# Attention tower of eight images: background matmuls one to a group, projection from head 3 on, reciprocal on 32 rows, search in a loop

**Trace summary.** How to read it: one execution, slowest core, us unless ns; L and a number is a source line. 1 busy time by engine, 2 the same in 40 slices (tenths; PEclk the granted TensorE clock), 3 DMA queues, 4 the chain that set the end, 5 groups by cost and what they waited for, 6 DMA issues and landing times.

```text
span 5090.9 us, 119898 instructions
## 1 busy us (share of the span) xinstructions
PE 4723.0 (93%) x42756; PEld 2310.9 (45%) x42756; DVE 1300.5 (26%) x2985; ACT 4596.2 (90%) x5018; POOL 45.6 (1%) x76
## 2 busy tenths in 40 slices
PE   3899999999999999999999999999999999999993
PEld 2444444444444444444444444444444444444442
DVE  6104001432114321152212421233211432001125
ACT  0899999999899998999999999999989999899991
POOL 0000000000000000000000000000000000000000
PEclk7999999999999999999999999999999999999996
DMA  4333332342332432332332342433332342332212
GB/s 141 69 57 83 55 49 56 68 109 40 62 74 72 94 53 54 62 86 78 55 74 53 81 93 40 82 61 87 71 60 55 64 115 37 62 61 44 58 29 66
DMA packets 132338, 344.87 MB, mean 68 GB/s; under 512 B 21709, under 2 KB 93848, under 8 KB 118424
## 3 DMA queue, kind: packets, MB, share of 16 engines
q1 hardware_dynamic: 131760, 336.83, 31.8%
HBM read 218.87 MB, written 117.87 MB: 66 GB/s over the span
## 4 chain that ended last, share of the span: by engine, by line
PE 67%; ACT 22%; issue 7%; DVE 3%; ACTq 1%; DMA 1%; SPq 0%; DVEq 0%
PE PO L989 31%; PE S L966 27%; ACT E L555 21%; PE PO L887 2%; PE PO L880 1%; PE PO L925 1%; PE PO L875 1%; PE PO L904 1%; PE PO L878 1%; PE PO L911 1%; DVE DX L728 0%; ACTq L553 0%; ACTq L548 0%; DVE XN L623 0%; DMA QA<-shift_scratch 0%
## 5 line engine op out<-in xcount | busy, mean ns | idle before, releaser
L555 ACT ACTIVATE E<-S 128x1008 f32<-128x1008 f32 x4992 | 4590.0, 1046 | 384.3 <-PE S L966 332.1
L989 PE MATMUL PO<-E,VX 128*32 128x393 f32 (+4 forms) x27136 | 2508.1, 486 | 24.6 <-issue 20.9
L966 PE MATMUL S<-QA,KA 50*128 50x504 f32 (+28 forms) x13120 | 1995.9, 390 | 201.8 <-ACT E L555 96.0
L966 PEld LDWEIGHTS S<-QA,KA 50*128 50x128 f32 x13120 | 1229.4, 185 | 1137.6 <-ACT E L555 819.5
L989 PEld LDWEIGHTS PO<-E,VX 128*32 128x32 f32 x27136 | 767.6, 109 | 1092.5 <-issue 508.0
L790 DVE COPY OB<-PO 128x393 f32<-128x393 f32 x128 | 72.8, 569 | 1343.9 <-PE PO L989 1343.9
L887 PE MATMUL PO<-XNT,WQK 128*128 128x224 f32 x448 | 149.9, 425 | 31.4 <-DVE QB L679 30.8
L679 DVE TENSOR_SCALAR QB<-PO,BQK 128x448 f32<-128x448 f32 (+1 forms) x112 | 76.6, 684 | 349.2 <-PE PO L887 346.1
L728 DVE RECIPROCAL DX<-DX 128x3138 f32<-128x3138 f32 x8 | 158.1, 19765 | 15.3 <-DMA DX<-o_scratch 15.3
L887 PEld LDWEIGHTS PO<-XNT,WQK 128*128 128x128 f32 x448 | 73.3, 201 | 137.8 <-issue 96.7
L751 DVE TENSOR_TENSOR VRES<-PO,H 128x512 f32<-128x512 f32 (+1 forms) x56 | 35.4, 632 | 324.2 <-PE PO L904 324.2
(11 more groups left out here) (80 smaller groups left out, 1172.3 us busy)
## 6 DMA issues: line engine op xcount, KB each, us to landing
QA<-qk_scratch SPq DMA_DIRECT2D x384, 196.1 KB
KA<-qk_scratch SPq DMA_DIRECT2D x384, 196.1 KB
qk_scratch<-PARTS SPq DMA_DIRECT2D x96, 448.0 KB, 3.0
o_scratch<-OB SPq DMA_DIRECT2D x128, 196.5 KB, 2.0
v_scratch<-VRES SPq DMA_DIRECT2D x32, 400.0 KB, 3.1
VH<-v_scratch SPq DMA_DIRECT2D x64, 200.0 KB, 3.0
DX<-o_scratch SPq DMA_DIRECT2D x48, 196.5 KB
PARTS<-o_scratch SPq DMA_DIRECT2D x48, 196.5 KB
```

Source lines behind the costliest of these rows:

```text
L555: nc.scalar.activation(E[:, at:at + UW].rearrange("p (n w) -> p n w", w=BW), S[u % SLOTS][:, :, 0:BW], ACT.Exp, scale=SCALE).then_inc(prob ...
L966: last = nc.tensor.matmul(S[u % SLOTS][0:r, n, at:at + w], KA[par][rows_, kt * P:kt * P + r].bitcast(F32R), QA[par][rows_, q0:q0 + w].bitc ...
L989: last = nc.tensor.matmul(PO[half][32 * j:32 * j + 32, to:to + c1 - c0], VX[par][0:r, kt, :], E[0:r, c0 % EW:c0 % EW + c1 - c0], start=kt ...
```

**Old kernel.**

| | before |
|---|---|
| median of 3 runs | 5090.42 us (5085.23 to 5090.98) |
| profiled execution, own time | 5092.65 us |
| its span in the profile | 5090.9 us |
| TensorE matmuls (PE) busy | 4723.0 us, 93% |
| ScalarE (ACT) busy | 4596.2 us, 90% |
| VectorE (DVE) busy | 1300.5 us, 26% |
| ScalarE's exponentials, idle before them | 384.3 us, of which 332.1 us until a score matmul |
| score matmuls, idle before them | 201.8 us |
| chain of waits, by engine | PE 67%, ACT 22%, issue 7%, DVE 3% |
| mean granted TensorE clock | 0.973 |

**Task.**

```python
h = patch_embed(x, W, b); h = concat(cls_tok, cls, h)              # (8, 3138, 128)
q, k, v = split_heads(layernorm(h) @ Wqkv.T + bqkv)                # 8 heads of 16
q, k = rope(q), rope(k)
attn = softmax(einsum('bhqd,bhkd->bhqk', q, k) * 16 ** -0.5)
h = h + einsum('bhqk,bhkd->bhqd', attn, v).merge_heads() @ Wproj.T + bproj
z = layernorm(h)
scores = softmax(mean(z, axis=1) @ Wg + bg)                        # one of 16 experts an image
h = h + gate * (z @ We[argmax] + be[argmax])
```

**Change tried.** A piece's background work is issued as parts, one behind a group: one matmul of a 128-token tile (embed, value, project, expert), two transposes (turn), or half a chunk (query, key). A piece of four tiles takes four groups. Projection begins in head 3, and the layout of the pieces over groups is a table. The sums are loaded as 32 rows of 786, inverted there, stored, and loaded again replicated over the 16 channels of a head. The residual and its bias are added ahead of the product with the inverse. The search's tiles run in a loop on TensorE, with a copied tile, and stand at group 0 of head 5. The diff, cut:

```diff
-SLOT_GROUPS = (1, 3, 5, 7, 9, 14, 16, 18, 20, 22)
-A_AT = {h: dict(zip(SLOT_GROUPS[:NG], range(NG * h, NG * h + NG))) for h in range(5)}
-C_AT = {5: dict(zip(SLOT_GROUPS[4:], range(0, 6))),
-        6: dict(zip(SLOT_GROUPS[:1] + SLOT_GROUPS[3:], range(6, 2 * NG))),
-        7: dict(zip(SLOT_GROUPS[:1] + SLOT_GROUPS[2:], range(2 * NG, NCP)))}
-MAXIMA_AT = (5, 2)
...
+def parts_of(kind, g):
+    n = GROUPS[g][1]
+    return {"turn": -(-n // 2), "query": 2, "key": 2, "route": 1, "gate": 1}.get(kind, n)
+def lay(*runs):
+    at = {}
+    for pieces, first, last, head, group in runs:
+        for i in range(first, last):
+            for part in range(parts_of(*pieces[i])):
+                at.setdefault(head, {})[group] = i, part
+                group += 1
+        assert group <= (SECOND if group - 1 < SECOND else GPH)
+    return at
+A_AT = lay((A_PIECES, 0, 3, 0, 1), (A_PIECES, 3, 6, 0, 14), (A_PIECES, 6, 7, 1, 1),
+           (A_PIECES, 7, 10, 1, 6), (A_PIECES, 10, 15, 1, 14),
+           (A_PIECES, 15, 18, 2, 1), (A_PIECES, 18, 21, 2, 14),
+           (A_PIECES, 21, 27, 3, 1), (A_PIECES, 27, 28, 3, 22),
+           (A_PIECES, 28, 32, 4, 5), (A_PIECES, 32, 35, 4, 18))
+C_AT = lay((C_PIECES, 0, 2, 3, 14), (C_PIECES, 2, 3, 4, 1), (C_PIECES, 3, 4, 4, 14), (C_PIECES, 4, 7, 5, 1),
+           (C_PIECES, 7, 13, 5, 14), (C_PIECES, 13, 14, 6, 1), (C_PIECES, 14, 15, 6, 3), (C_PIECES, 15, 17, 6, 8),
+           (C_PIECES, 17, 20, 6, 14), (C_PIECES, 20, 23, 7, 1))
...
+MAXIMA_AT = (5, 0)
+ROUTE_HEAD, LOGITS_AT = 6, 21
...
-        QM, KM = VRES[0:KR, 0:N], XNT[0:KR, :]
         PARTS = sb("PARTS", [C, PARTS_, N])
-        NUM = PARTS[:, 0, :]
+        QM, KM = PARTS[0:KR, 0, :], PARTS[0:KR, 1, :]
...
-            def load_sums(c, i, tile, arrived, g, u):
+            def load_sums(c, turn, g=None, u=0):
+                for half in range(2):
+                    wait_apart(sp, o_stored[half], 16 * HEADS * turn + 16, passed)
+                for h in range(HEADS):
+                    paced(g, u + PACE * h)
+                    sp.dma_start(SUMS[4 * h:4 * h + 4, :], o_img[c, h, :, 1, 0, :]).then_inc(sums_in, 16)
+            def store_inverse(c, turn):
+                wait_apart(sp, inverted, turn + 1, passed)
+                sp.dma_start(r_s[c].rearrange("h j w -> (h j) w"), SUMS[:]).then_inc(inverse_stored, 16)
+            def load_den(c, turn, g=None, u=0):
+                wait_apart(sp, inverse_stored, 16 * turn + 16, passed)
                 for half in range(2):
                     for j in range(4):
                         q = HALF * half + JW * j
                         w = min(J_WIDTHS[j], N - q)
                         paced(g, u + PACE * (4 * half + j))
-                        sp.dma_start(tile[:, q:q + w],
-                                     o_img[c, :, j, i, :, JW * half:JW * half + w]).then_inc(arrived, 16)
-            def load_den(c, turn, g=None, u=0):
+                        sp.dma_start(DEN[:, q:q + w],
+                                     r_s[c, :, j, JW * half:JW * half + w][:, None, :].to_broadcast([HEADS, HD, w])
+                                     ).then_inc(den_in, 16)
...
-            def load_attention(c, g=None, u=0):
-                load_sums(c, 0, NUM, num_in, g, u)
-                for i, (t0, t1) in enumerate(QUARTERS):
-                    paced(g, u + PACE * (8 + i))
-                    sp.dma_start(H[:, t0:t1, :], h_s[c, :, t0:t1, :]).then_inc(h_in, 16)
+                    for j in range(4):
+                        q = HALF * half + JW * j
+                        w = min(J_WIDTHS[j], N - q)
+                        paced(g, u + PACE * (4 * half + j))
+                        sp.dma_start(NUM[:, q:q + w],
+                                     o_img[c, :, j, 0, :, JW * half:JW * half + w]).then_inc(num_in, 16)
...
+                            load_sums(previous(b), b, g, 28)
+                    if h == 2:
+                        with sp.If(b > 0):
+                            store_inverse(previous(b), b)
                             load_den(previous(b), b, g, 28)
...
+                            load_residual(previous(b), g, 44)
+                            load_attention(previous(b), g, 52)
...
+            load_residual(B - 1)
+            load_sums(B - 1, B)
+            load_attention(B - 1)
+            store_inverse(B - 1, B)
             load_den(B - 1, B)
-            load_attention(B - 1)
...
-                dve.wait_ge(den_in, OLOADS * 16 * (turn + 1))
-                cc.link(nc.vector.reciprocal(DEN[:], DEN[:]), turn, apart=True)
+                dve.wait_ge(sums_in, HEADS * 16 * (turn + 1))
+                nc.vector.reciprocal(SUMS, SUMS).then_inc(inverted, 1)
...
-                nc.vector.tensor_tensor(NUM[:], NUM[:], DEN[:], ALU.mult).then_inc(attn_ready, 1)
                 dve.wait_ge(h_in, 16 * NQT * (turn + 1))
                 cc.link(nc.vector.tensor_tensor(H[:], H[:], BP[:, None, :].to_broadcast([P, NT, C]), ALU.add), turn, apart=True)
+                dve.wait_ge(num_in, OLOADS * 16 * (turn + 1))
+                wait_apart(dve, den_in, OLOADS * 16 * (turn + 1), passed)
+                nc.vector.tensor_tensor(NUM, NUM, DEN[:], ALU.mult).then_inc(attn_ready, 1)
...
+                    if h == 2:
+                        with dve.If(b > 0):
+                            den_job(b)
...
+                    if h == 3:
                         with dve.If(b > 0):
                             attention_job(b)
...
+            def tiles(kind, g, part):
+                t, n = 4 * g, GROUPS[g][1]
+                return range(t + 2 * part, t + min(2 * part + 2, n)) if kind == "turn" else range(t + part, t + part + 1)
...
-                    def tile(t, q, r):
+                    def tile(t, r):
+                        wait_apart(pe, m_tile, NT * (HEADS * a + head) + t + 1, passed)
                         for c in range(NMAX):
                             pe.wait_ge(m_reduced, n0 + NMAX * t + c + 1)
-                            nc.tensor.matmul(PO[1][0:r, 0:WMAX], q, KM[:, MAX_AT[c]:MAX_AT[c] + WMAX],
+                            nc.tensor.matmul(PO[1][0:r, 0:WMAX], MQ[:, 0:r], KM[:, MAX_AT[c]:MAX_AT[c] + WMAX],
                                              start=True, stop=True).then_inc(m_scored, 1)
-                    for t in range(NT):
-                        tile(t, QM[:, t * P:t * P + rows_of(t)], rows_of(t))
+                    with pe.Fori(0, NT - 1) as t:
+                        tile(t, P)
+                    tile(NT - 1, LAST)
...
-                        for first in (i, i - 1):
-                            half = i - first
-                            bank = bank_of(first)
-                            if first in a_at:
-                                with pe.If(b < B - 1):
-                                    if half == 0:
-                                        pe.wait_ge(o_out[bank], HEADS * b + h + 1 - bank + 1)
-                                        if a_at[first]:
-                                            pe.wait_ge(a_drained, NA * following(b) + a_at[first])
-                                    before_piece(following(b), a_at[first], PO[bank], half)
-                            if first in c_at:
-                                with pe.If(b > 0):
-                                    if half == 0:
-                                        pe.wait_ge(o_out[bank], HEADS * b + h + 1 - bank + 1)
-                                        if c_at[first]:
-                                            pe.wait_ge(c_drained, NCP * b + c_at[first])
-                                    after_piece(b, c_at[first], PO[bank], half)
+                        bank = bank_of(i)
+                        if i in c_at:
+                            piece, part = c_at[i]
+                            with pe.If(b > 0):
+                                if part == 0:
+                                    pe.wait_ge(o_out[bank], HEADS * b + h + 1 - bank + 1)
+                                    if piece:
+                                        pe.wait_ge(c_drained, NCP * b + piece)
+                                after_piece(b, piece, PO[bank], part)
+                        if i in a_at:
+                            piece, part = a_at[i]
+                            with pe.If(b < B - 1):
+                                if part == 0:
+                                    pe.wait_ge(o_out[bank], HEADS * b + h + 1 - bank + 1)
+                                    if piece:
+                                        pe.wait_ge(a_drained, NA * following(b) + piece)
+                                    if pieces_in(c_at, bank):
+                                        pe.wait_ge(c_drained, NCP * b + pieces_in(c_at, bank)[-1] + 1)
+                                before_piece(following(b), piece, PO[bank], part)
```

(163 more changed lines are left out.)

30 lines of the change are left out of this document (15 added, 15 removed).

**Estimate beforehand.** ScalarE's exponentials set the pace in steady stretches, with TensorE slower in groups carrying two background matmuls. Spreading 91, loop 40 and end 10 us make about 140 us: 5090 - 140 = 4950 us, range 4890 to 5020 us.

**Outcome.** New time over old: 0.9837, so faster.

| | before | after |
|---|---|---|
| median | 5090.69 us (4 runs) | 5006.55 us (4 runs, 5003.45 to 5008.24) |
| ratio, 95% interval | | 0.9837 [0.9819, 0.9854] |
| span in the profile | 5090.9 us | 5003.3 us |
| before the first exponential | 141.97 us | 143.02 us |
| first to last exponential | 4847.46 us | 4763.75 us |

The account below looks back on a forecast made before the run.

Parts of the forecast that it names:

- the term for spreading: Groups with background: one matmul each instead of two brings 52 doubled groups an image to ScalarE's pace, 91 us saved.
- the one for the loop: TensorE's jump over the search: looping its 175 matmuls removes most of a 7 us stop, 40 us in eight passes.
- The end: After the last head: reciprocal falls from 19.78 to about 5 us, residual addition moves ahead, store and reload cost 8; net 10 us.
- The way to the other side: In each of 64 heads, 156 conditional parts an image break TensorE's instruction stream once more: about 5240 us; slower 0.05.

**Why the prediction was right in its direction and its range, and off in its sum.**

The prediction was 4950 us with a range of 4890 to 5020; measured were 5006.55 us. It forecast about 140 us less and 84 came. That the time lies in the range is in part luck: the term for spreading came out 64.5 us too large and the one for the loop 33.7 us too small. With the 40 us that the loop was given, the time would have been about 5040 us.

**Main cause.** The kernel got faster because TensorE no longer jumps, once per image, over a search of 175 matmuls written out in a row, which never runs with these inputs. With the loop alone, put into the kernel before, the time fell from 5090.32 to 5016.65 us, 73.7 us.
**The stop at the jump: the place was right, the size too small.** The prediction read TensorE's 4.53 us without a wait in head 5, and the following half-speed scores, as the cost of the jump. It put that at about 7 us (the rows it read give 4.53 + 1.02), and gave the loop 40 us. With the loop alone head 5 took 49 us less over the eight images. What the prediction missed is a second stop, 2.98 us at group 11 of head 7 in image 1, some 177 us behind the jump. In images 1 to 6 that group took 7.9 us in the mean, and 3.0 us with the loop alone, where head 7 took 28 us less over the eight images. In image 1 head 7 went from 83.9 to 78.0 us and head 5 from 82.7 to 75.2. With the search written out in the changed kernel two stops of 3.43 and 3.93 us stood in head 5. All these stops are waits for instructions. They come in fetches of 16 KB; there were 404 before, 411 with the search written out again, 393 with the loop. Each stop has a fetch in it, and TensorE went on 1.3 to 2.1 us after the end of the last one. The fetch in the second stop started 25 to 26 us behind the fetch before it, in all six images, where 12.3 us is the median. The Trainium skill, page "Runtime: NRT & Kernel Launch", section "Instruction fetch mechanics", says that a taken branch whose target lies outside the two pages at hand forces a fetch of the target before execution goes on; the fetches in the stops at the jump agree. Why the fetch in head 7 came late, and why the other kernel has its second stop in head 5, is not shown by any run.

**A lone background matmul in each group: this is the step that failed.** The prediction said that a group with two background matmuls costs 0.25 us too much, that there were 52 such groups an image, and that a group with one matmul runs "about 2.75 to 2.79 us, ScalarE's pace", for 91 us in all. With the matmuls put back into adjacent pairs, ends of the pieces unchanged, the changed kernel took 5033.06 us: spreading is worth 26.5 us, less than a third. The sum itself was loose: there are 48 such groups, as the last tile of each kind stands alone, and 3.11 us against 2.75 to 2.79 would be 0.32 to 0.36 us, not 0.25. Two readings were wrong. Half of the pair's 0.64 us was taken for a matmul alone, and the trace after shows mostly 0.42 to 0.45 us. And the 2.75 us of ScalarE came from a stretch that had background in it; without any, a head takes 70.5 us, 2.71 us a group. So a group with a lone matmul still takes 1.49 + 0.43 + 0.98 = 2.90 us and loses 0.19, and one with a pair takes 1.49 + 0.64 + 0.98 = 3.11 us and loses 0.40. By these lengths four lone ones (0.76) win next to nothing over two pairs (0.80). What spreading won in head 2 lies in the first doubled group behind quiet ones: by the starts of the exponentials it took 3.3 to 3.5 us in the kernel with the pairs. Placed as two, none, none, two, where every pair stands behind quiet groups or the pair of the piece before, the kernel took 5040.19 us. Why that first group is so long was not tried. The Trainium skill, page "TensorE: Matmul & The Clock Gate", section "Step-by-step: what each phase is for", says that in a stream one matmul's drain overlaps the next one's fill, which a matmul standing alone cannot hide. The 0.42 to 0.45 us for one and 0.64 for two go the same way, but the lone one here stands between other matmuls, and no run shows that this is the reason.

**What the sum left out: a wait at three head starts.** Runs of background pieces now end at the last group of heads 0, 5 and 6. TensorE then stood for VectorE's drain before the next head's first scores, 1.07 us at head 7 of image 1 in the trace, with ScalarE idle 1.32 us behind it. With that wait moved behind those scores the kernel took 4986.38 us, 20.2 us less. The new layout thus gave back most of what spreading won.

**The end.** Predicted were 10 us, and the stretch behind the last exponential shrank by 4.9, from 101.44 to 96.56 us. The reciprocal is as forecast, 5.07 us for 19.78. The store and second load were put at 8 us, and from the end of the reciprocal to the landing of the last copy are 16.4 us. The residual addition left the chain, 3.42 us, but 3.77 us of projection matmuls came into it. From the start of the reciprocal to the first drain of the projection the time grew, from 26.7 to 29.1 us. What was won is that the reciprocal starts sooner, 10.8 us behind the last exponential in place of 16.9.

**The way to the other side** (the 156 conditional parts stop TensorE once in each head) did not come: in the kernel after, from 1040 to 1140 us (heads 4 and 5 of image 1), the longest "issue" in the chain is 0.54 us, and head 2, with a part in 21 of its 26 groups, took 74.1 us against 75.4 before.

Together: 73.7 (loop) + 26.5 (spread) + 4.9 (end) - 20.2 (head starts) = 84.9 us, for 84.1 measured. The four come from different kernels, and with the 82.8 us that the loop is worth in the changed kernel the sum would be 94.0, so that they add up this well is in part luck.

**What to carry to other kernels.**

A conditional body that never runs can still cost time when it is long and written out. Look in the chain for "issue" of some microseconds at the same place in each iteration, count what is jumped over, and put it in a loop. Before work is spread to fill slack, take the slack from a stretch without that work and the cost of one piece from a piece that stands alone. When the ends of background runs move, look at what waits for them at the next boundary.

**What the runs showed of the hardware.**

- 161 matmuls fewer in a body that never ran (14 instead of 175) took 73.7 us off 5090, over eight images: 9.2 us an image, twice the stop that the chain shows at the jump itself.
- Each of the stops at the jump and in head 7 was a wait for an instruction fetch of 16 KB, also the one at group 11 of head 7, some 177 us behind the jump, where none had started for 25 to 26 us.
- Behind the stop at the jump TensorE ran at its lower level. Six score entries took 2.00 us right behind the 4.53 us without work in head 5 of image 1, at a granted clock of 0.50, and 0.98 us some 42 us later. The mean granted clock of that head was 0.96, and 1.00 with the loop, where TensorE never stood for so long in it. Of the two levels, 1.2 and 2.4 GHz, this is a short time at the lower.
- Two adjacent background matmuls of 128 columns held the chain 0.64 us, one alone mostly 0.42 to 0.45.
